# Self-attention of a fused two-layer kernel: PSUM banks split four for maxima and two for scores, instead of three and three

### What is the reference?

```python
h = _ln(x, ln1_g, ln1_b)
qkv = _lin(h, attn_qkv_w, attn_qkv_b)
q, k, v = jnp.split(qkv, 3, axis=-1)
a = _attend(_heads(q), _heads(k), _heads(v), causal=True)
x = x + _lin(a, attn_proj_w, attn_proj_b)

def _attend(q, k, v, causal):
    scores = jnp.einsum('bhqd,bhkd->bhqk', q, k) * HD ** (-0.5)
    if causal:
        scores = jnp.where(jnp.tril(jnp.ones((sq, sk), bool)), scores, -jnp.inf)
    w = jax.nn.softmax(scores, axis=-1)
    return jnp.einsum('bhqk,bhkd->bhqd', w, v)
```

### What was edited?

The ring of banks for maxima (MP) has four entries instead of three, and the ring for scores (SC) two instead of three. The waits follow from MP and SC; instructions, their sizes and their order on each engine are the same.

```diff
@@ -829,7 +829,7 @@
     NQ = S // CH
     NW = B * G
     STACK = 3 * DH
-    PT, QR, MP, SC, AR, SR = 6, 4, 3, 3, 2, 3
+    PT, QR, MP, SC, AR, SR = 6, 4, 4, 2, 2, 3
     LAG, MARGIN = 6, 2
     SUMMED = {1: (1, 1, 0, 0), 2: (2, 2, 1, 0), 3: (2, 2, 2, 1)}
 
@@ -950,8 +950,8 @@
     dens = st.put("sa_dens", [P, 2, CH // DH], 176)
     ones = st.sb("sa_ones", [P, DH])
     att = st.put("sa_att", [P, 2, CH], 202.5)
-    sc = banks[:, 0:3, :]
-    mp = banks[:, 3:6, :]
+    sc = banks[:, 0:2, :]
+    mp = banks[:, 2:6, :]
     out = banks[:, 6, :]
     den = banks[:, 7, :]
```

### What did one profiled run look like?

One profiled execution on the slowest core, in us unless ns is written; L12 is line 12 of the kernel. 1 busy time (PEld: TensorE's weight loads), 2 busy tenths in 40 slices (PEclk: granted clock), 3 DMA queues, 4 the chain that ended last, 5 costly groups with the idle time before them and its releaser, 6 DMA issues.

```text
span 3581.9 us, 56395 instructions
## 1 busy us (share of the span) xinstructions
PE 3517.4 (98%) x21224; PEld 2605.9 (73%) x21224; DVE 1874.8 (52%) x3903; ACT 1450.4 (40%) x2688; POOL 1229.4 (34%) x952
## 2 busy tenths in 40 slices
PE   8999999999999999999999999999999999999998
PEld 7997888888888864544544544548888888888887
DVE  6886333333332267666666666657777743333332
ACT  5886111111222225555555555555565641111111
POOL 3687100000221124545545545465555450000000
PEclk9999999999999989999999999999999999999999
DMA  3444111111245462313313313222222241111010
GB/s 118 134 134 148 55 48 49 50 50 48 83 154 188 178 175 69 90 46 78 93 43 81 90 42 84 67 65 63 72 83 84 70 134 36 36 35 35 37 45 12
DMA packets 227365, 286.68 MB, mean 80 GB/s; under 512 B 26390, under 2 KB 110102, under 8 KB 227120
## 3 DMA queue, kind: packets, MB, share of 16 engines
q1 hardware_dynamic: 224768, 280.50, 25.9%
q10 hardware_dynamic: 2352, 2.88, 0.3%
HBM read 173.49 MB, written 109.31 MB: 79 GB/s over the span
## 4 chain that ended last, share of the span: by engine, by line
PE 50%; issue 5%; POOL 5%; DVE 3%; ACT 1%; POOLq 0%; DVEq 0%; ACTq 0%
PE b_banks L1259 9%; PE b_banks L1277 8%; PE b_banks L1245 7%; PE b_banks L80 7%; PE b_banks L82 7%; PE b_banks L81 7%; PE b_banks L1286 4%; POOL b_e L1733 1%; DVE b_sa_part_max L1153 1%; POOL b_x_lo L1706 1%; POOL b_res L1715 1%; PE b_banks L1293 1%; POOL b_y L1729 1%; DVE b_sa_scrap L1156 0%; ACT b_sa_pt L1198 0%
## 5 line engine op out<-in xcount | busy, mean ns | idle before, releaser
L1198 ACT ACTIVATE b_sa_pt<-b_banks 128x512 f32<-128x512 f32 (+3 forms) x1280 | 607.5, 537 | 469.3 <-PE b_banks L1259 461.6
L1153 DVE TENSOR_REDUCE b_sa_part_max<-b_banks 128x1 f32<-128x512 f32 x768 | 482.5, 683 | 156.9 <-PE b_banks L1245 156.2
L1259 PE MATMUL b_banks<-early_sa_q,early_sa_k 97*128 97x512 f32 (+3 forms) x1280 | 491.1, 402 | 10.7 <-ACT b_sa_pt L1198 5.6
L1245 PE MATMUL b_banks<-early_sa_k,early_sa_q 96*128 96x512 f32 (+1 forms) x1264 | 468.7, 389 | 7.0 <-DVE b_sa_part_max L1153 2.6
L1259 PEld LDWEIGHTS b_banks<-early_sa_q,early_sa_k 97*128 97x128 f32 x1280 | 238.6, 190 | 298.9 <-ACT b_sa_pt L1198 151.0
L1156 DVE CUSTOM_DVE_ANT_0 b_sa_scrap<-b_banks,b_sa_mask_row 128x128 bf16<-128x128 f32 x496 | 228.3, 486 | 171.5 <-PE b_banks L1245 167.5
L343 ACT ACTIVATE b_ff_act_out<-b_banks,cols 128x512 f32<-128x512 f32 x128 | 88.3, 690 | 566.8 <-PE b_banks L82 566.8
L1245 PEld LDWEIGHTS b_banks<-early_sa_k,early_sa_q 96*128 96x128 f32 x1264 | 243.4, 193 | 96.4 <-DVE b_sa_part_max L1153 49.3
L343 ACT ACTIVATE a_ff_act_out<-a_banks,cols 128x512 f32<-128x512 f32 x128 | 88.3, 690 | 550.9 <-PE a_banks L82 550.9
L349 DVE CAST b_ff_h_hi<-b_ff_act_out 128x512 fp32r<-128x512 f32 x128 | 76.9, 601 | 447.3 <-ACT b_ff_act_out L343 447.3
L1110 POOL TENSOR_TENSOR b_sa_acc<-b_sa_acc,b_sa_pt 128x1024 f32<-128x1024 f32 x128 | 304.1, 2402 | 19.8 <-ACT b_sa_pt L1198 19.0
(11 more groups left out here) (252 smaller groups left out, 7745.6 us busy)
## 6 DMA issues: line engine op xcount, KB each, us to landing
early_sa_k<-qk SPq DMA_DIRECT2D x96, 256.0 KB, 4.3
early_sa_q<-qk SPq DMA_DIRECT2D x93, 256.0 KB, 4.6
a_ff_raw<-norm_t SPq DMA_DIRECT2D x64, 256.0 KB, 5.3
qk<-a_ff_w_hi SPq DMA_DIRECT2D x12, 1024.0 KB, 4.2
qk<-a_ff_w_lo SPq DMA_DIRECT2D x12, 1024.0 KB, 6.5
a_x_raw<-in_x_t SPq DMA_DIRECT2D x32, 256.0 KB, 3.8
a_res<-in_x SPq DMA_DIRECT2D x32, 256.0 KB, 3.8
y_a<-a_normed SPq DMA_DIRECT2D x32, 256.0 KB, 2.1
```

The lines of the kernel that those rows point to most:

```text
L1153: dve.tensor_reduce(found, mp[:, i % MP, 0:width], AX_X, ALU.max).then_inc(item_read, 1)
L1198: act.activation(pt[:, g % PT, h, start:CH], sc[:, (g * HG + h) % SC, start:CH], ACT.Exp, scale=SCALE).then_inc(exp_done, 1)
L1245: pe.matmul(mp[:, i % MP, 0:width], qs[n % QR][0:STACK, h, t * P:t * P + P], ks[u][block_][0:STACK, h, 0:width], start=True, stop=True).th ...
L1259: pe.matmul(sc[:, (g * HG + h) % SC, start:CH], ks[u][k // TT][0:STACK + 1, h, k % TT * P:k % TT * P + P], qs[n % QR][0:STACK + 1, h, star ...
```

### How fast was the old version?

| | |
|---|---|
| time, median of 3 runs | 3584.7 us (3584.18 to 3584.7) |
| profiled execution, its own time | 3583.65 us |
| its span | 3581.9 us |
| TensorE busy over the span | 3517.4 us (98%) |
| VectorE, ScalarE, GpSimd busy | 1874.8 (52%), 1450.4 (40%), 1229.4 us (34%) |
| 1292 to 2400 us: TensorE, VectorE, ScalarE, GpSimd busy | 1090.67, 742.18, 632.86, 552.92 of 1108 us |
| 1400 to 2300 us: granted TensorE clock | 1.00 |

### What was predicted before the run?

The prediction took TensorE to bound self-attention, losing time only where it waits for a bank. It summed 3584.7 + 50 (lost score bank) - 27 (fourth maxima bank) to about 3608 us, 8 times in 10 between 3578 and 3642.

### What happened to the run time?

Change in run time: +2.0%.

The changed kernel takes 3654.42 us (median of 4 runs, 3652.13 to 3655.7), the kernel before 3584.44 us beside it: a ratio of 1.0196, 95% interval 1.0184 to 1.0208. The change makes it 70 us slower.

What follows compares the result with a forecast made beforehand.

Steps and rivals of the forecast that it cites:

- That TensorE sets the pace there, and that the sum is a loss: In self-attention, about 1100 of 3582 us, TensorE sets the pace; slower overall, about 3608 us, chance 0.70.
- The third score waits for the first exp, the fourth for the second: In a burst of four scores in self-attention, the lost score bank adds these waits, about 50 us in all.
- the burst that the prediction had read: Self-attention burst with scores starting near 1853.05, 1853.52, 1853.99 and 1854.46 us, exps back to back from 1853.49.
- The price of one burst, 0.23 us: Third score would start at 1854.16, fourth at 1854.69 instead of 1854.46: 0.23 us late per burst.
- "more": Scores with no maxima product between them would wait longer than 0.23 us; no size given.
- The count, 224 bursts and 5 us for the narrow units: A quarter of 896 full-width exps, 224 bursts, costs about 51 us; narrow diagonal units add perhaps 5; taken as 50.
- What the fourth maxima bank gives, 27 us: Of weight-load waits for VectorE, 49.3 and 17.1 us, some 32 us cost time; about 27 us come back.
- The way to the other side, the waits for exps hidden in dense maxima: Maxima burst is the bottleneck: 10 us added, 32 saved, 3563 us; chance 0.17 for faster by over 0.2%.

### Why was the prediction wrong in size, and what the cause is?

**The main cause.** TensorE issues four scores in a row (a burst), with maxima products between them, and then the products with V. A score's bank is free again only after its matmul has started the exp (0.54 us from start to start), the exp has run (0.60 us at full width) and the release has reached TensorE (0.05 us): about 1.19 us. With three banks the fourth score of a burst is the first that reuses a bank of the same burst, 1.51 us after the first score, and no wait is due. (Where no product stands between the scores it waited even then, until 1.19 us after the first.) With two banks the third reuses one, and TensorE would get to it 1.04 us after the first. It waits, its weight load is no longer hidden behind a running matmul, and the fourth comes late too. With the score bank taken away alone, the kernel took 3675.3 us: the lost score bank costs 91 us. The fourth maxima bank on top of it brought the kernel to 3654.4 us, 21 us back. The balance is the 70 us.

**That TensorE sets the pace there, and that the sum is a loss: right.** The stage grew by 70 us at the same clock, while VectorE and ScalarE worked as long per instruction as before and only idled more.

**The third score waits for the first exp, the fourth for the second: right.** In the burst that the prediction had read, the third and fourth score moved from 1.04 and 1.51 to 1.19 and 1.75 us after the first. Two pairs of runs, each with the banks split three and three and again four and two, tie the loss to this wait (the sides are told apart by the times between the starts of matmuls). With every exp at half its columns, which frees a bank 0.21 us sooner, the split cost 17 us instead of 70: the score side added 47 us instead of 100, while the maxima side gave back 31 us as before. With a unit's maxima products moved so that more of them stand between the second and the third score, it cost 4 us. Not all of that is the shorter wait: the score side added 49 us instead of 100, and the fourth maxima bank gave back 46 us instead of 31, since the maxima now came closer together.

**The price of one burst, 0.23 us: nearly right for the burst that was read, too low on average.** The prediction took the four exps of 2.10 us in total as 0.525 us each. They overlap: one takes 0.597 us and they start 0.494 us apart, and what frees the bank is the full 0.597 us. The Trainium skill, page "ScalarE: Activation LUTs", section "What ACT_TABLE_LOAD costs", states that back-to-back ACTIVATEs overlap by about 93 ns. The trace agrees within 10 ns: 0.597 less 0.494 is 103 ns. The misreading put the end of the first exp 0.07 us too early, but the end of the second, which sets the fourth score and with it the burst, only 0.04 us. So this burst took 0.27 us more with the score bank taken away alone, not far from 0.23. The average over all bursts was 0.29 us, because the burst that was read is one of the cheaper kinds: the 64 of its kind (all scores and products 512 columns wide, one product between each two scores) cost 0.26 us each, those with narrower products in the same places 0.43 us, and the 31 full-width ones without a product between the last two scores 0.50 us, which the prediction named as "more" and left out.

**The count, 224 bursts and 5 us for the narrow units: the step that failed, and the larger miss.** The prediction divided the 896 full-width exps by four and gave the narrow units on the diagonal 5 us. The burst isn't a unit: it takes the last two heads of one unit and the first two of the next. So only 144 bursts have four full-width scores (43 us in all with the score bank taken away alone, 0.30 us each), and 175 bursts have narrow scores, fewer than 512 columns, among them. These 175 cost 50 us, 0.28 us each and as much as the others: in 79 of them two narrow scores follow two full ones and wait for their wide exps (26 us, 0.32 us each), in 79 others two full ones follow two narrow ones (17 us, 0.22 us each). Put together: about 319 bursts at 0.29 us make 92 us, where the prediction had 50. The count, 95 bursts more at 0.23 us, makes up 22 us of the gap, the price, 319 times 0.06 us, the other 19 us.

**What the fourth maxima bank gives, 27 us: nearly right, for a smaller reason.** The maxima side got 31 us shorter, and 31 us is what the waits of the weight loads leave when 0.18 us is taken off each (66.4 us less 196 times 0.18; the prediction wrote 32). But 12 us of the waits went already when the score bank was taken away alone, because a TensorE that waits for exps gives VectorE time, and the fourth bank was worth 21 us.

**The way to the other side, the waits for exps hidden in dense maxima: true of few bursts only.** Where two products stood on both sides of the second score, the lost bank cost nothing (0.00 us each in 13 full-width bursts), and neither where one stood before it and two after it, all 512 columns wide (0.00 us each in 10). Most bursts have one product in a gap, or none, or narrow ones.

The Trainium skill, page "Perfetto Trace Analysis", section "Optimization Strategy", reads the same gap repeating on the engine that should be saturated as a possible sign of too few SBUF or PSUM buffers. This case agrees: the weight loads of scores waited for ScalarE 621 times after the change, 236 times before.

### What carries over to other kernels?

Size a ring of PSUM banks by the round trip of one bank, from the matmul's start to the reader's end and the release, against the spacing inside the tightest burst of the engine that fills it, and not against the average pace: ScalarE was busy 57% of this stage, and yet one bank of three was worth 91 us. Take the reader's duration from a single instruction, since a run of n instructions divided by n leaves their overlap out, and count the bursts as the engine issues them, not as the loop names them. Where an order can be chosen, the same two banks lose less when other work is placed between the second and the third fill; look then at what that does to the other ring, for here the same move made the kernel with three and three banks 34 us slower.

### What did the runs show of the hardware that I had not expected?

A matmul whose weight load had to wait costs more than the wait: the next matmul started 0.33 us after it instead of 0.235 us, since the load, otherwise hidden under the matmul before it, stood in the open for 0.10 us (medians of 0.338 and 0.234 us over all full-width scores with a full-width maxima product behind them). Back-to-back exps of 128x512 each took 0.597 us but started 0.494 us apart, and the waiting matmul's load started 0.05 us after the end of the full 0.597 us, not after 0.494.
